# Sorted feed-forward in two sides by batches, with tiles of 256 rows, and routing in five pieces

## The chip, the cores and the metric

The kernel runs on one core of a Trainium2 chip. The metric is the device time of one execution in microseconds (us). The core has five engines that run their own instruction streams in order and meet through semaphores: TensorE (PE), VectorE (DVE), ScalarE (ACT), GpSimd (POOL) and SyncE (SP, which here only issues DMAs). The change was made to a kernel that had already been tuned.

## What is computed

The input is 8 batches of 1024 rows of 128 features, all in float32. The reference runs four stages, each with a layer norm in front and a residual behind it; here cut to what matters:

```python
x = x + attention(layernorm(x))
x = x + ffn(layernorm(x))          # stage 1 of the feed-forward below, k = 0
x = x + ssm(layernorm(x))          # causal convolution, a recurrence over the rows, a gate
x = x + ffn(layernorm(x))          # the same weights again, k = 1

def ffn(x):                        # N_EXPERTS 8, N_SHARED 1, TOP_K 2, FFN 128
    shared_out = swiglu(x @ sw1 + sb1) @ sw2 + sb2
    probs = softmax(x @ gate_w + gate_b)
    topk_probs, topk_idx = top_k(probs, 2)
    out_e = swiglu(x @ rw1[e] + rb1[e]) @ rw2[e] + rb2[e]       # for every expert e
    return shared_out + sum_e(out_e * cw[e])                    # cw: the two shares, else 0
```

So each row goes through the shared expert and through the two experts with its highest probabilities, and the two results are weighted by those probabilities.

## The kernel before

X, the residual stream of all 8192 rows, stays in SBUF (`X[P, 64, 128]`). Attention runs batch by batch (`attend`), the state space stage (SSM) too, in eight steps of 128 rows (`sequence`, t = 0 to 7). The feed-forward is not computed batch by batch but sorted:

- **Routing** of a batch runs beside the attention or SSM of the batches after it. `r_stats`, `r_power`, `r_mean` and `r_norm` normalise its rows into `xrow` (2 buffers), `r_turn`, `r_turned` and `r_logits` give the logits, and `r_chain` is a chain of 30 small DVE operations of which each waits for the one before it: choice of two experts, the two shares, and the place of each row among the rows of its expert (`pos`). `r_exp` on ACT and `r_ranks` on PE stand in the middle of it. A running count `run` goes from batch to batch.
- **Sorting**: `r_scatter` on POOL writes 128 rows per indirect DMA into `sorted_rows` in DRAM, one region per expert, two DMAs for each of the 8 row groups of a batch, so 16 a batch. `rows_shared` on SP copies the batch unsorted for the shared expert. In SSM the scatters of batch b-3 and b-2 stand at t = 0 to 2 and 4 to 7 of batch b.
- **Experts**: `experts(k)` on each engine goes through a fixed stream of tiles of 512 rows (`G4 = 4` groups of 128): 16 shared tiles, `NR_T` = 39 routed ones. 14 shared tiles come first; beside them the last two batches are routed (`rows_of_last`), then `tile_map` computes which rows and which expert each routed tile takes. SP then clears the rows behind the end of each expert (`tails_cleared`), waits until all scatters have landed, and starts the routed tiles (`rows_for`). For a routed tile SP reads two numbers from SBUF and issues two DMAs, 264 KB of rows and 257 KB of weights; PE transposes, multiplies by the two halves of the first weight (`e_hidden`) and by the second (`e_output`); ACT copies and applies silu; DVE gates (`e_gate`), adds the bias (`e_bias`) and finds where the rows go and with what share (`e_where`, 5 operations); ACT multiplies by the share (`e_share`, 4 operations of 128 columns); POOL scatters 4 times 128 rows into `expert_rows`, in token order. PE works two tiles ahead with `e_rows` and one ahead with `e_hidden`. `ybuf`, which POOL reads, has 3 buffers, rows and weights have 4.
- **Back to X**: `expert_rows` on SP loads one batch in token order (1 MB, 2 buffers `ycb`), and `combined` on DVE adds its two halves to X. For k = 0 the first three batches are combined before SSM starts, the others in it; for k = 1 all eight at the end, each followed by the store to the output.

The order on each engine is the order of the code. At the end of attention, PE and SP wait for `a_x`, the last write of X, before they start `experts(0)`, and for `m_x` before `experts(1)`.

## Time and profile before

| | |
|---|---|
| median of 3 runs | 1646.13 us (1643.37 to 1646.54) |
| the profiled execution | 1641.8 us |
| its span, first to last instruction | 1640.0 us |
| busy: PE, DVE, ACT, POOL | 1204.4, 971.2, 715.2, 864.0 us |
| indirect DMAs on POOL: into `expert_rows` | 312, 307.1 us |
| indirect DMAs on POOL: into `sorted_rows` | 256, 271.5 us |
| mean granted TensorE clock | 0.89 of full speed |

No engine is busy for the whole of it, and the shares are averages over stages with different limits: attention until about 400 us, the first expert stage to 702, SSM from there to 1291, the second expert stage to 1594, and then the loads, adds and stores at the end. So each stage has to be read by itself.

### The profile page before, as it was taken

To read this page: it belongs to the slowest core of one execution; us is meant where nothing else is said; L and a number is where in the kernel's file an instruction comes from. 1 tells how busy PE (TensorE), PEld (TensorE's weight loads), DVE (VectorE), ACT (ScalarE), POOL (GpSimd) and SP (SyncE) were. 2 spreads that over 40 slices of the span, in tenths; PEclk is the share of its full clock that TensorE was granted. 3 is DMA by queue.
4 is the path that set the end of the run, shared out by engine and by line. 5 is a ranking of instruction groups with operands and counts; after the bars stand their busy time and mean duration, and the time that the engine had idled before them with its cause. 6 is when DMAs were issued, how large, how long until landed. Compare 5 with 4: busy or idle time off the path is not lost. (4 is left out here: it accounts for less than half of the span.)

```text
span 1640.0 us, 24182 instructions
## 1 busy us (share of the span) xinstructions
PE 1204.4 (73%) x6780; PEld 956.3 (58%) x6780; DVE 971.2 (59%) x3134; ACT 715.2 (44%) x1627; POOL 864.0 (53%) x1000
## 2 busy tenths in 40 slices
PE   3998888987739766337988979788797873977620
PEld 3888777886526434226877757567676652644410
DVE  4668777774646333245678777777666564534314
ACT  2555555554416444324544535344353341644420
POOL 1013444544435777723454748576675634777760
PEclk9999999998969899758989989898897996999865
DMA  7100110112336555221210202112020235555518
GB/s 154 34 1 31 36 36 24 38 41 80 94 121 176 161 151 153 63 102 53 78 41 39 108 11 111 46 51 79 17 82 24 67 93 173 162 156 148 143 58 291
DMA packets 79896, 144.47 MB, mean 88 GB/s; under 512 B 16882, under 2 KB 37929, under 8 KB 76692
## 3 DMA queue, kind: packets, MB, share of 16 engines
q1 hardware_dynamic: 56236, 105.61, 20.9%
q0 software_dynamic: 18176, 34.14, 6.2%
q10 hardware_dynamic: 5352, 3.17, 1.1%
q8 instruction: 57, 0.93, 0.3%
q14 instruction: 75, 0.61, 0.1%
HBM read 91.45 MB, written 57.42 MB: 91 GB/s over the span
## 5 line engine op out<-in xcount | busy, mean ns | idle before, releaser
L469 POOL DMA_INDIRECT expert_rows<-AF,ids x312 | 307.1, 984 | 132.2 <-issue 71.7
L457 POOL DMA_INDIRECT sorted_rows<-xrow,pos x256 | 271.5, 1061 | 151.7 <-DVE pos L1393 81.9
L646 ACT ACTIVATE AF<-AF,shr 128x128 f32<-128x128 f32 x312 | 99.5, 389 | 171.8 <-DMA expert_rows<-AF,ids 171.8
L978 PEld LDWEIGHTS PS<-AF 128*128 128x128 f32 x624 | 81.5, 199 | 141.4 <-DVE AF L1463 125.6
L968 PE MATMUL PS<-AF 128*128 128x512 f32 x312 | 157.6, 630 | 0.0
L978 PE MATMUL PS<-AF 128*128 128x128 f32 x624 | 90.9, 291 | 88.1 <-DVE AF L1490 88.1
L1476 DVE TENSOR_SCALAR idf<-AF,mpf 128x4 f32<-128x4 f32 x78 | 20.4, 261 | 211.6 <-DMA expert_rows<-AF,ids 175.7
L1170 PE MATMUL PS<-wt,AF 128*128 128x256 f32 x512 | 133.7, 408 | 0.0
L1070 PE MATMUL PS<-AF 128*128 128x128 f32 x1024 | 126.1, 276 | 9.7 <-DVE AF L1640 9.7
L1070 PEld LDWEIGHTS PS<-AF 128*128 128x128 f32 x1024 | 122.0, 192 | 15.6 <-issue 13.3
L955 PE MATMUL PS<-mk,AF 128*128 128x128 f32 x440 | 75.9, 302 | 72.3 <-DMA AF<-sorted_rows 68.8
L627 ACT ACTIVATE AF<-PS 128x512 f32<-128x512 f32 x110 | 64.3, 584 | 124.2 <-PE PS L955 123.4
L1170 PEld LDWEIGHTS PS<-wt,AF 128*128 128x128 f32 x512 | 101.5, 209 | 13.8 <-issue 1.0
L718 ACT ACTIVATE AF<-PS,nbias 128x1024 f32<-128x1024 f32 x64 | 71.2, 1112 | 76.9 <-DVE nbias L1634 76.8
L955 PEld LDWEIGHTS PS<-mk,AF 128*128 128x128 f32 x440 | 58.8, 158 | 76.1 <-DMA AF<-sorted_rows 63.5
L1630 DVE TENSOR_REDUCE nmx<-PS 128x1 f32<-128x1024 f32 x64 | 78.2, 1222 | 41.6 <-PE PS L321 41.6
L556 POOL TENSOR_TENSOR xD<-y,xD 128x256 f32<-128x256 f32 x56 | 40.8, 728 | 106.2 <-DVE y L1819 106.2
L1083 PE MATMUL PS<-mk,AF 128*128 128x128 f32 x512 | 68.9, 279 | 25.4 <-ACT AF L730 20.4
L1805 DVE TENSOR_TENSOR_SCAN AF<-AF,eye 128x512 f32<-128x512 f32 x64 | 78.9, 1233 | 11.6 <-DMA AF<-decay_rows 11.6
L968 PEld LDWEIGHTS PS<-AF 128*128 128x128 f32 x312 | 58.5, 209 | 42.8 <-issue 41.1
L447 POOL TENSOR_TENSOR frs<-fve,half 128x8 f32<-128x8 f32 x16 | 26.5, 1656 | 104.6 <-DVE fve L1307 104.6
L1210 PEld LDWEIGHTS PS<-AF 128*128 128x128 f32 x512 | 75.9, 213 | 9.6 <-DVE AF L1812 5.3
(282 smaller groups left out, 3019.1 us busy)
## 6 DMA issues: line engine op xcount, KB each, us to landing
AF<-sorted_rows SPq DMA_DIRECT2D x110, 264.0 KB, 3.3
AF<-expert_weights SPq DMA_DIRECT2D x78, 257.0 KB, 2.8
ycb<-expert_rows SPq DMA_DIRECT2D x16, 1024.0 KB, 6.7
AF<-decay_rows SPq DMA_DIRECT2D x8, 2048.0 KB, 7.4
sorted_rows<-xrow SPq DMA_DIRECT2D x16, 528.0 KB, 2.8
expert_rows<-AF,ids POOLq DMA_INDIRECT x312
sorted_rows<-zeros SPq DMA_DIRECT2D x16, 264.0 KB, 2.4
X<-in_L_attn_a_Q_dram SPq DMA_DIRECT2D x8, 512.0 KB, 4.3
```

Source lines behind the costliest of these rows:

```text
L457: pool.indirect_dma_start(xs_dram, bass.IndirectOffsetOnAxis(ap=pos[:, par, t, n:n + 1], axis=0), xrow[:, par, t, :], None).then_inc(s["r_ ...
L469: pool.indirect_dma_start(y_dram, bass.IndirectOffsetOnAxis(ap=ids[:, i % 6, j:j + 1], axis=0), ybuf[:, i % 3, j * P:(j + 1) * P], None, b ...
L646: act.activation(ybuf[:, i % 3, c], yb1[:, q % 2, c], ACT.Copy, scale=shr[:, i % 6, j:j + 1]).then_inc(s["r_do"], 1)
L718: act.activation(Pr[:, t % 2, :], PS[:, 2 * (t % 2):2 * (t % 2) + 2, :], ACT.Exp, bias=nbias[:, t:t + 1], accum_out=lsum[:, t:t + 1]).then ...
L955: m = pe.transpose(PS[:, q % 2, j * P:(j + 1) * P], x[:, j, 0:D], ident)
L968: pe.matmul(PS[:, bank_h(k, q, j), :], w[:, j * F:(j + 1) * F], xTs[:, q % 2, :], start=True, stop=True).then_inc(s["r_dh"], 1)
L978: m = pe.matmul(PS[:, BANK_Y[k], c], gat[:, q % 2, c], w[:, 2 * F:2 * F + D], start=True, stop=True)
L1070: m = pe.matmul(PS[:, 6, 0:D], PT[:, t % 2, k * P:(k + 1) * P], vf[:, k, :], start=(k == 0), stop=(k == T - 1))
L1170: pe.matmul(PS[:, 2, 0:DI], xT2[:, par, c], wt[:, w, :], start=(w == 0), stop=(w == PAD))
L1210: m = pe.matmul(PS[:, 5, h * HD:(h + 1) * HD], MT[:, h, :], xdt[:, t % 2, h, :], start=False, stop=(h == H - 1))
L1630: dve.tensor_reduce(nmx[:, t:t + 1], PS[:, 2 * (t % 2):2 * (t % 2) + 2, :], AX.XY, ALU.max, negate=True).then_inc(s["a_nm"], 1)
L1805: dve.tensor_tensor_scan(Lx, dB[:, par, t * H:(t + 1) * H, :].rearrange("p h t -> p (h t)"), eye4[:].rearrange("p h t -> p (h t)"), 0.0, A ...
```

## The change

The sorted rows are kept in two sides. Side 0 holds the first `FIRST[k]` batches (6 for k = 0, 5 for k = 1), side 1 the rest; each has its own regions, counts and part of the tile map. A tile has 256 rows (`GJ = 2`), so that there are 32 shared and 78 routed tiles in a stage; 8 shared tiles come first (`LEAD`), and the others stand one after every two routed ones. The routed tiles of side 0 need only the batches of side 0. The routing of the last two batches, their scatters and the map of side 1 stand between tiles. `xrow` has three buffers. The waits of PE and SP for the end of attention are gone, and SP waits for the last decay scan (`m_L`) instead of the last X in SSM.

The shares are no longer sorted with the rows but kept in token order (`shares`). `e_share` is gone; `rows_scaled` on ACT multiplies the rows when they are back in `ycb`, 8 operations of 128 columns for each half batch. `ycb` has 4 buffers of half a batch. Rows outside a region are marked by the cleared rows themselves (`void`, with a far index), which leaves one operation in `e_where`. `r_chain` has 26 operations and `r_shares` 3; in SSM they stand in five pieces of 8, 5, 5, 4 and 4 at t = 0, 1, 3, 4 and 7, ahead of `gated`, and the scatters of batch b-3 stand singly in every step.

```diff
-            sp_.wait_ge(s["a_x"], 2 * B)
+            sp_.wait_ge(s["r_vd"], 16 * 2 * NE)
             experts(0)
...
             def experts(k):
                 for n in range(NQ):
+                    if n == 12:
+                        rows_shared(routed(k, B - 2))
+                    if n == 30:
+                        rows_shared(routed(k, B - 1))
                     if n == 6:
-                        rows_shared(routed(k, B - 2))
-                    if stream()[n] == ("r", 0):
-                        rows_shared(routed(k, B - 1))
-                        tails_cleared(k)
+                        tails_cleared(k, 0)
+                    if n == 44:
+                        tails_cleared(k, 1)
+                    for sd in range(2):
+                        if stream()[n] == ("r", tiles_of(k, sd)[0]):
+                            side_ready(k, sd)
                     rows_for(k, n)
                 all_scattered(k)
...
+            def rows_of_last(k, i):
+                if k == 0:
+                    if 2 <= i < 10:
+                        r_scatter(routed(k, B - 2), i - 2, i - 1)
+                    if 14 <= i < 22:
+                        r_scatter(routed(k, B - 1), i - 14, i - 13)
+                else:
+                    if i == 0:
+                        r_scatter(routed(k, B - 3), 0, 4)
+                    if 2 <= i < 6:
+                        r_scatter(routed(k, B - 3), i + 2, i + 3)
+                    if 8 <= i < 16:
+                        r_scatter(routed(k, B - 2), i - 8, i - 7)
+                    if 20 <= i < 28:
+                        r_scatter(routed(k, B - 1), i - 20, i - 19)
...
+            def rows_scaled(k, u):
+                c = k * 2 * B + u
+                act.wait_ge(s["r_yl%d" % (u % 4)], 16 * (c // 4 + 1))
+                act.wait_ge(s["r_sh"], 3 * (k * B + u // 2 + 1))
+                for t in range(HT):
+                    for n in range(2):
+                        y = ycb[:, u % 4, t, n, :]
+                        act.activation(y, y, ACT.Copy, scale=shares[:, n, u * HT + t:u * HT + t + 1]).then_inc(s["r_yc"], 1)
...
             def e_bias(k, n):
...
                 dve.wait_ge(s["r_dy"], q + 1)
-                reached(dve, s["r_do"], G4 * routed_until(k, n - 1))
-                reached(dve, s["r_sx"], shared_until(k, n - 1))
+                if what == "r":
+                    reached(dve, s["r_ys%d" % (i % 3)], 16 * GJ * (i // 3))
+                else:
+                    reached(dve, s["r_sx"], shared_until(k, n))
```

DVE's own `rows_of_last` calls `tile_map(k, 0)` at n = 0, the chain of batch 6 at n = 2 to 8, `r_stats` of batch 7 at n = 4, its chain at n = 20 to 25, and `tile_map(k, 1)` at n = 34.

On POOL, between attention and SSM, this stood before (L457 is `r_scatter`, L469 the scatter of results):

```order
63 L496 TENSOR_TENSOR nrm<-nrm,half 128x4
64 L457 DMA sorted_rows<-xrow,pos 78336x132 x6
65 L447 TENSOR_TENSOR frs<-fve,half 128x8
66 L457 DMA sorted_rows<-xrow,pos 78336x132 x32
67 L469 DMA expert_rows<-AF,ids 16384x128 x156
```

and this stands there after (L491 is `r_scatter`, L521 the scatter of results):

```order
63 L491 DMA sorted_rows<-xrow,pos 123392x130 x12
64 L550 TENSOR_TENSOR nrm<-nrm,half 128x4
65 L481 TENSOR_TENSOR frs<-fve,half 128x8
66 L521 DMA expert_rows<-AF,ids 16384x128 x4
67 L491 DMA sorted_rows<-xrow,pos 123392x130 x2
68 L521 DMA expert_rows<-AF,ids 16384x128 x2
69 L491 DMA sorted_rows<-xrow,pos 123392x130 x2
```

The 32 scatters of the last two batches have moved from ahead of the result scatters to between them, and 12 scatters of batch 5 stand ahead of attention's last norm.

On POOL in SSM, a step of a batch b of 3 or more, before (L561 carries the state, L556 joins it, L542 to L549 prepare the next rows):

```order
317 L542 TENSOR_TENSOR AF<-AF,dtv 128x256
318 L544 TENSOR_TENSOR xD<-AF,bc 128x256
319 L549 TENSOR_TENSOR xw<-AF,dec 128x256
320 L457 DMA sorted_rows<-xrow,pos 78336x132 x4
321 L532 TENSOR_TENSOR yrs<-yms,half 128x1
322 L542 TENSOR_TENSOR AF<-AF,dtv 128x256
```

and after (L611, L606 and L592 to L599 are the same operations):

```order
250 L582 TENSOR_TENSOR yrs<-yms,half 128x1
251 L491 DMA sorted_rows<-xrow,pos 123392x130
252 L592 TENSOR_TENSOR AF<-AF,dtv 128x256
253 L594 TENSOR_TENSOR xD<-AF,bc 128x256
254 L599 TENSOR_TENSOR xw<-AF,dec 128x256
255 L491 DMA sorted_rows<-xrow,pos 123392x130
256 L611 TENSOR_TENSOR hc<-AF,dec 128x256
257 L606 TENSOR_TENSOR xD<-y,xD 128x256
```

Groups of 2 and 4 scatters have become single ones on either side of the row preparation, in every step.

## Rows read from the trace of the kernel before

**Rows 1.** Page, costliest groups: line, operation, count | busy, mean ns | idle before, releaser
```profile
L469 POOL DMA_INDIRECT expert_rows<-AF,ids x312 | 307.1, 984 | 132.2 <-issue 71.7
L457 POOL DMA_INDIRECT sorted_rows<-xrow,pos x256 | 271.5, 1061 | 151.7 <-DVE pos L1393 81.9
...
L556 POOL TENSOR_TENSOR xD<-y,xD 128x256 f32<-128x256 f32 x56 | 40.8, 728 | 106.2 <-DVE y L1819 106.2
```

**Rows 2.** Busy time by stretches; columns as in the first line
```profile
core 0: us, PE busy (x) PEld busy (x) DVE busy (x) ACT busy (x) POOL busy (x), PEclk, DMA share, GB/s
404.00:502.50 98.50, 60.81 (x294) 41.20 (x293) 54.90 (x162) 32.30 (x57) 33.53 (x33) 0.82 0.36 114
502.50:600.00 97.50, 77.99 (x368) 50.09 (x366) 46.25 (x152) 51.60 (x127) 74.63 (x76) 0.95 0.57 160
703.00:750.30 47.30, 21.25 (x68) 15.43 (x68) 21.09 (x78) 19.00 (x39) 7.58 (x10) 0.60 0.35 133
824.30:888.20 63.90, 58.47 (x327) 49.81 (x327) 48.48 (x146) 32.79 (x89) 30.06 (x47) 0.92 0.13 51
888.20:955.60 67.40, 60.13 (x329) 49.92 (x328) 53.22 (x164) 32.90 (x89) 43.57 (x59) 0.92 0.18 68
955.60:1170.70 215.10, 174.39 (x983) 144.94 (x982) 157.06 (x485) 98.34 (x267) 145.07 (x189) 0.93 0.16 58
1291.10:1393.30 102.20, 63.08 (x302) 42.84 (x303) 54.89 (x162) 33.22 (x58) 41.02 (x42) 0.82 0.41 127
1594.50:1640.00 45.50, 0.00 (x0) 0.00 (x0) 19.57 (x16) 0.00 (x0) 0.04 (x1) 0.50 0.82 277
```

**Rows 3.** POOL in order of time: start, us, line, operation, idle before
```profile
394.22 1.04 POOL L496 TENSOR_TENSOR nrm<-nrm,half 128x4 f32<-128x4 f32 x1 [1.60 <-DVE nrm L1657]
...
482.79 0.96 POOL L457 DMA_INDIRECT sorted_rows<-xrow,pos  x1 [0.30 <-issue]
502.50 0.99 POOL L469 DMA_INDIRECT expert_rows<-AF,ids  x1 [18.76 <-ACT AF L646]
...
701.96 0.98 POOL L469 DMA_INDIRECT expert_rows<-AF,ids  x1 [0.30 <-issue]
```

**Rows 4.** SP's DMA issues in order of time, start of the routed tiles
```profile
471.73 9.13 SPq L358 DMA_DIRECT2D sorted_rows<-zeros  x8
...
487.09 0.35 SPq L385 DMA_DIRECT2D AF<-expert_weights  x1
488.21 0.34 SPq L377 DMA_DIRECT2D AF<-sorted_rows  x1
489.31 0.34 SPq L385 DMA_DIRECT2D AF<-expert_weights  x1
489.75 1.48 SPq L377 DMA_DIRECT2D AF<-sorted_rows  x2
```

**Rows 5.** DVE in order of time, first and last operation of `tile_map`
```profile
464.33 0.16 DVE L1407 TENSOR_TENSOR nev<-run,consts 128x8 f32<-128x8 f32 x1
...
470.66 0.06 DVE L1440 MEMSET turn<- 128x1 f32 x1
```

**Rows 6.** PE in order of time, `e_output` of two tiles in a row
```profile
495.29 1.05 PE L978 MATMUL PS<-wsh,AF 128*128 128x128 f32 x8
...
498.34 1.05 PE L978 MATMUL PS<-AF 128*128 128x128 f32 x8
```

**Rows 7.** Chain of waits in the second expert stage, the longest and a short landing of scatters
```profile
1485.36 2.09 DMA expert_rows<-AF,ids
...
1547.20 5.24 DMA expert_rows<-AF,ids
```

**Rows 8.** ACT in order of time, `e_share` of one tile
```profile
560.65 1.28 ACT L646 ACTIVATE AF<-AF,shr 128x128 f32<-128x128 f32 x4 [1.50 <-DMA expert_rows<-AF,ids]
```

**Rows 9.** DVE at the end, first adds of the third and of the last batch
```profile
1610.77 1.23 DVE L1516 TENSOR_TENSOR X<-X,ycb 128x1024 f32<-128x1024 f32 x1 [5.18 <-DMA ycb<-expert_rows]
...
1633.85 1.23 DVE L1516 TENSOR_TENSOR X<-X,ycb 128x1024 f32<-128x1024 f32 x1 [2.19 <-DMA ycb<-expert_rows]
```

More of the change, by code:

```diff
@@ L268, in routed, with rows_out, side, tiles_of @@
                 return None
-            return k, b, k * B + b, (k * B + b) % 2, (k * B + b) // 2
-        def stream():
-            order = [("s", g) for g in range(NG - 2)]
-            r, g = 0, NG - 2
-            while r < NR_T:
-                order += [("r", n) for n in range(r, min(r + 2, NR_T))]
-                r += 2
-                if g < NG:
+            return k, b, k * B + b, (k * B + b) % 3, (k * B + b) // 3
+        def rows_out(c, par):
+            return len([i for i in range(c) if i % 3 == par])
+        def side(k, b):
+            return int(b >= FIRST[k])
+        def tiles_of(k, sd):
+            first = 2 * FIRST[k] * S // GT + NE - 1
+            return (0, first, NR_T)[sd:sd + 2]
+        def stream():
+            order = [("s", g) for g in range(LEAD)]
+            g = LEAD
+            for r in range(NR_T):
+                order.append(("r", r))
+                if r % 2 == 1 and g < NG:
                     order.append(("s", g))
@@ L447, in r_power, with r_scatter @@
                 pool.tensor_tensor(frs[:], fve[:], half[:], ALU.pow).then_inc(s["r_rs"], 1)
-            def r_scatter(r, first, end):
+            def r_scatter(r, first, end, of=(0, 1)):
                 k, b, c, par, uses = r
-                if first == 0:
+                if first == 0 and of[0] == 0:
                     pool.wait_ge(s["r_ps"], c + 1)
@@ L508, in attend @@
                 if b >= 2:
-                    r_scatter(routed(0, b - 2), 2, 5)
+                    r_scatter(routed(0, b - 2), 2, T if last else 6)
                 norm_power(b, 1)
@@ L886, in sequence @@
                         r_norm(r, 4 * (t - 3), 4 * (t - 2))
+                    if t in (2, 5) and b + 3 < B:
+                        rows_scaled(0, 2 * (b + 3) + (t == 5))
                 if last:
@@ L895, in _ @@
             softplus_exp(0)
+            rows_scaled(0, 3)
             last_tap(0, 0, 0)
@@ L904, in _ @@
             rows_norm(1, 1)
+            rows_scaled(0, 4)
+            rows_scaled(0, 5)
             batches(act, sequence)
             experts(1)
+            for u in range(2 * B):
+                rows_scaled(1, u)
         @block.tensor
@@ L975, in e_output @@
                 reached(pe, s["r_db"], q)
-                for j in range(G4):
+                for j in range(GJ):
                     c = slice(j * P, (j + 1) * P)
@@ L1437, in tile_map @@
-                dve.wait_ge(s["r_mi"], k * 4 + 3)
-                dve.tensor_scalar(faraway[:], faraway[:], FAR, None, ALU.mult).then_inc(s["r_mi"], 1)
-                dve.wait_ge(s["r_mi"], k * 4 + 4)
+                then(dve.tensor_tensor(pe3[:, 0], by_tile(no), by_expert(ends), ALU.is_ge))
+                dve.tensor_reduce(mp[:, 0, :], pe3[:, 0], AX.X, ALU.add).then_inc(s["r_mi"], 1)
+                then(dve.tensor_tensor(pe3[:, 1], pe3[:, 0], by_expert(tiles), ALU.mult))
+                then(dve.tensor_reduce(mp[:, 1, :], pe3[:, 1], AX.X, ALU.add))
@@ L1912, in _ @@
             experts(1)
-            for b in range(B):
-                combined(1, b)
+            for u in range(2 * B):
+                combined(1, u)
 _INS = ['L0_attn_a_Q', 'L0_attn_a_rot_w', 'L0_attn_a_scale', 'L0_attn_a_bias', 'L0_attn_b_W_in',
```

468 lines of the change are left out of this document (233 added, 235 removed).

## The prediction

> **What bounds the kernel now.** I read the list of costliest groups first, then busy time by stretches cut at the stage borders, then the order in time on single engines at the borders.
>
> The two groups at the top are indirect DMAs on POOL [rows 1]. POOL is busy for only 53% of the span, but in the expert stages it is the clock: from the first result scatter at 502.50 us to the last at 701.96 there are 156 scatters, 155 steps in 199.46 us, 1.287 us each, and the idle time before one is 0.30 us of issue, not a wait [rows 3]. In 502.5 to 600 POOL's 76 operations fill 74.6 us of busy time and some 23 us of issue, all of it; PE is busy 78 of 97.5 us [rows 2]. So the expert stages cost POOL's count of scatters times 1.287 us, as long as the others keep up.
>
> Ahead of each stands a stretch in which POOL does little: 404 to 502.5 us, POOL busy 33.5 of 98.5, and 1291.1 to 1393.3 us, 41.0 of 102.2 [rows 2]. There the last batches are routed and scattered, and only then does SP clear the tails (8 issues in 9.13 us from 471.73), load the first tile at about 486 [rows 4], and 16.5 us later POOL starts [rows 3]. That lead-in is what the change attacks.
>
> In SSM a batch takes 63.9 us without scatters, 67.4 with some, and then 215.1 / 3 = 71.7 with a full set [rows 2]. PE's busy time does not grow with it (58.5, 60.1, 58.1 a batch), POOL's does (30.1, 43.6, 48.4). PE is the floor at 58 to 60.
>
> **First expert stage.** The number of result scatters stays: 78 tiles of 2 against 39 of 4, 156. Only their start moves. What has to come first now: attention's last norm on POOL stood at 394.22 [rows 3]; 6 more scatters ahead of it put it at about 392.6 + 6 × 1.26 = 400.2, 6 us later (0.96 + 0.30 us a scatter [rows 3]; it had waited 1.6 us, since 392.6). DVE's last adds follow to 403.5. That delay is nearly paid for by the rows of the shared tiles, which no longer wait for it. Then `tile_map(0, 0)`: 6.4 us before [rows 5], fewer and smaller operations now, I take 4.5, and two gates and a bias of 256 columns ahead of it, 1.5 us: done at 409.5. SP clears 8 tails, 9.1 us [rows 4], to 419; the last must land, 2.5 us; then rows and weights at 1.1 us an issue, five issues until the third tile's rows are on their way, 3 us to land, and hidden and output products, bias: first result scatter at about 433, against 502.5. PE sits half idle there, so its clock will be at the lower of its two levels (1.2 GHz) for part of it, which I count as 1 to 2 us in the 433.
>
> From there POOL has 156 + 32 = 188 scatters, since those of the last two batches are now among them: 433.3 + 188 × 1.287 = 675.3. Before, the same sum ends at 703. **28 us less**, if POOL never starves.
>
> Do the others keep up at 2.57 us for a routed tile and 5.15 for two with a shared one between?
> - PE: one tile of 512 rows takes 498.34 − 495.29 = 3.05 us when PE is the limit [rows 6], so 256 rows 1.52, three of them 4.6 of 5.15. Its clock was 0.95 there [rows 2].
> - SP: an issue with a number read from SBUF takes 1.10 to 1.14 us, one without 0.44 [rows 4]. Two routed tiles and a shared one are 4 × 1.12 + 0.44 = 4.95 of 5.15. Before it was the same 4.95 in 10.3. This is the thinnest cover; in the last 30 tiles it is 2.24 of 2.57. The second clearing, 9.1 us at n = 44, falls where POOL does four scatters a tile (5.15 us) and has four loaded tiles in front of it, so it is hidden.
> - `ybuf`: `e_bias` of tile i now waits until the scatters of i − 3 have landed. Landings in the chain take 2.09 to 5.24 us [rows 7], 28 of them 3.0 on average. The loop is 2.57 + 3.0 + 0.5 for the bias = 6.1 us of the 3 × 2.57 = 7.7 there are.
> - ACT and DVE have fewer and shorter operations: `e_share` was 1.28 us a tile [rows 8].
> - DMA: twice the weights, 257 KB each 2.57 us instead of 5.15: 50 GB/s on top of 160, and the busy share of the DMA engines goes from 0.57 [rows 2] to some 0.75.
>
> None is late by these numbers, two are near. I take 5 us for the places where one slips (chain pieces on DVE, SP waiting for DVE at n = 30): **−23 us**, bounds −28 and −5.
>
> The result scatters land in 2.09 to 5.24 us with the DMA engines about half busy [rows 2, 7], and the change makes them busier. The Trainium skill, "DMA: Bandwidth & Descriptors", section "Latency and other measured facts", gives the access time of HBM as 0.2 us on average and 2 us at high load. If every landing grew by those 1.8 us, the `ybuf` loop would be an estimated 7.9 us instead of 6.1, 0.07 us a tile over POOL's 2.57, some 10 us in both stages; by the rows it stays hidden. The second rival is that mechanism with prices from rows.
>
> **Between the stages.** 703 to 750.3 us is a chain: load, adds, norms, softplus, first taps, decay rows [rows 2]. ACT gets 48 operations of `rows_scaled` in it. Four such operations take 1.28 us [rows 8], so eight about 2.5. Two sets lie ahead of the first `rows_norm`, covered by smaller loads; two more delay the copies behind it, and DVE's order gets norms of batch 1's second half ahead of the taps (4.2 us where 2.5 stood); two more and 2.8 us of adds sit behind the first scan. Sum: 2.5 + 2.5 + 1.7 + 2.8, less 1.5 for the half loads, **+8 us**; bounds +2 (hidden, ACT was busy 19 of 47 us) and +12.
>
> **SSM.** A step takes about 8 us. With 2 scatters in every step POOL has 30.1 / 8 = 3.8 + 2.6 = 6.4 us of work in 8, and the idle time it had before joining, 106.2 / 56 = 1.9 us [rows 1], takes one of them. The 67.4 us batch is the nearest row to this: it had 10 scatters in twos and the whole chain. I take 66.5 us for the five batches with scatters and 65.5 for the one before: 3 × (71.7 − 66.5) + 2 × 3 for the last two + 1.9 = 23.5. `rows_scaled` stands at t = 2 and 5 of five batches, 10 × 2.5 us on an ACT that is busy 33 of 64 us: I charge 4. Adds are about the same work, chain pieces 2 operations fewer. **−19 us**, bounds −35 (all at 63.9) and +5 (no gain, `rows_scaled` half exposed).
>
> **Second expert stage.** The loads start at the last scan, about 5 us before the end of SSM. `tile_map` is then done at 1300.5, by the same 23.8 us as above the first scatter comes at 1324, and with 8 of the 48 sorting scatters already out, 156 + 40 = 196 remain: 1324 + 252.3 = 1576.6, against 1594.5. −18, and 4 for slips: **−14**, bounds −18 and 0.
>
> **Tail.** 45.5 us now at 277 GB/s and a DMA share of 0.82 [rows 2]; a batch every (1633.85 − 1610.77) / 5 = 4.62 us [rows 9]. Now ACT scales 16 halves at 2.5 us, 40, that is 5.0 a batch, plus the load of the first half 4, last adds 1.4 and store 4: 49.4. **+4**, bounds 0 and +8.
>
> **Sum**: −23 + 8 − 19 − 14 + 4 = −44. The span 1640 becomes 1596, the execution 1641.8 becomes 1598. The median of the runs is 4.3 us above that execution, so 1602.
>
> **Rivals.**
> 1. SSM gains nothing. For it: the path in a step also goes through DVE and PE, the pieces of the chain now stand ahead of `gated`, for which PE waits, and ACT gets more. Against it: the 67.4 us batch. −44 + 19 + 5 = −20: 1626.
> 2. Landings set the tile. If they average 5.2 us instead of 3.0 (the longest row as the rule, with the DMA share at 0.75), the loop is 8.3 us for 3 tiles, 2.77 a tile, 0.2 × 156 = 31 more, of which a third is hidden where POOL sorts: −44 + 21 = −23: 1623.
> 3. Slower: SP becomes the bound. It issues in order, and the weights of tile i wait for the bias of i − 4. Each such wait that SP cannot spend ahead adds to 4.95. With 0.6 us a routed tile lost, a pair takes 6.15 and the last tiles 2.85: 24 × 1.0 + 30 × 0.3 = 33 us a stage, 66 in all, less the 9 already allowed, and more in the lead-ins: +13 to +20: 1662. It decides from 44 / 156 = 0.28 us over 2.57 on average, 2.85 us a tile.
> 4. The lead-in doesn't shrink, as tiles of side 0 still wait for something late. The order shows no such wait. 1640.
>
> **Chances.** The sum as forecast (1575 to 1618) 0.56; rivals 1 and 2 0.14 each; rival 3 0.08; rival 4 0.02; better than 1575 0.06. The range takes in all but rivals 3 and 4 and the low end: 1572 to 1638. 0.2%, 3.3 us, is about what a measurement of this kernel can tell from no change. Faster by more 0.88, within 0.03, slower 0.09.
>
> **What would show it.** First result scatter near 433 and last near 680, steps of 1.29 us between; the second stage's last near 1547 (1581 less the 34 us gained by then); SSM batches near 66.5 us and POOL never on the chain for more than one scatter; ACT back to back in the tail. I am wrong if POOL waits for DVE's bias between result scatters (rivals 2, 3; SP's issues without gaps tell which), if the batches stay at 70, or if the first result scatter comes after 450.

## The result and the profile after

| | before | after |
|---|---|---|
| median of 4 runs each, on one chip | 1646.34 us (1643.37 to 1649.61) | 1626.47 us (1621.39 to 1634.48) |
| the profiled execution | 1641.8 us | 1621.39 us |
| its span | 1640.0 us | 1619.5 us |

The ratio is 0.9877, with a 95% interval of 0.985 to 0.9904: about 20 us faster, where 44 were forecast. Cut at events that both traces have, the 20.5 us between the two spans come from here:

| stretch | before | after | difference | forecast |
|---|---|---|---|---|
| start to last result scatter, k = 0 | 702.0 | 673.9 | -28.1 | -23 |
| to the first decay scan | 48.3 | 55.0 | +6.7 | +8 |
| first to last decay scan (SSM) | 533.9 | 537.5 | **+3.6** | **-19** |
| to last result scatter, k = 1 | 309.4 | 302.7 | -6.7 | -14 |
| to the end | 46.4 | 50.4 | +4.0 | +4 |

The cuts are not quite those of the forecast: it booked the adds that stand behind the first scan, 2.8 us, under the second row, while here they fall into SSM. And SSM is two things. Its first batch took 66.3 us from scan to scan where it had taken 57.6 (+8.7), and the seven others together 471.2 instead of 476.3 (-5.1).

The costliest groups on the page of after, which answer to [rows 1]:

```profile
L521 POOL DMA_INDIRECT expert_rows<-AF,ids x312 | 307.2, 985 | 105.8 <-issue 81.0
L491 POOL DMA_INDIRECT sorted_rows<-xrow,pos x256 | 259.6, 1014 | 98.4 <-issue 62.5
...
L606 POOL TENSOR_TENSOR xD<-y,xD 128x256 f32<-128x256 f32 x56 | 40.8, 728 | 105.6 <-DVE y L1867 105.6
```

The work of POOL is what it was. L606, the joining of the state (L556 before), waits as long for DVE as ever: the second wait that the forecast wanted to use up is still there.

POOL in order of time, after, at the edges of both expert stages (to be read beside [rows 3]):

```profile
430.56 1.03 POOL L521 DMA_INDIRECT expert_rows<-AF,ids  x1 [6.30 <-DVE AF L1538]
...
673.85 0.97 POOL L521 DMA_INDIRECT expert_rows<-AF,ids  x1 [0.30 <-issue]
...
1304.63 1.65 POOL L481 TENSOR_TENSOR frs<-fve,half 128x8 f32<-128x8 f32 x1 [31.37 <-DVE fve L1357]
1306.46 1.03 POOL L491 DMA_INDIRECT sorted_rows<-xrow,pos  x1 [0.18 <-issue]
...
1316.64 1.00 POOL L521 DMA_INDIRECT expert_rows<-AF,ids  x1 [0.30 <-issue]
...
1569.09 0.98 POOL L521 DMA_INDIRECT expert_rows<-AF,ids  x1 [0.30 <-issue]
```

The first stage starts its results at 430.56 us (forecast 433) and runs 187 steps in 243.3 us, 1.301 each, with the waits for biases in it. The second starts them late, 50.3 us after the last scan at 1266.36.

Busy time by stretches of after, columns as in [rows 2]: the first expert stage, the gap to SSM, SSM from the second batch's first scan to the last scan, the second expert stage, the tail:

```profile
430.50:673.90 243.40, 181.23 (x1021) 153.35 (x1020) 117.20 (x352) 88.89 (x208) 182.11 (x188) 0.92 0.67 188
673.90:728.80 54.90, 22.21 (x68) 15.95 (x68) 19.48 (x75) 32.35 (x87) 6.98 (x9) 0.58 0.29 102
795.15:1266.36 471.21, 398.57 (x2211) 338.47 (x2211) 359.11 (x1025) 237.59 (x649) 293.77 (x397) 0.91 0.14 51
1316.60:1569.10 252.50, 184.70 (x1020) 158.25 (x1020) 116.12 (x342) 88.91 (x208) 192.50 (x196) 0.91 0.64 181
1570.00:1616.00 46.00, 0.00 (x0) 0.00 (x0) 21.38 (x31) 37.92 (x128) 0.08 (x1) 0.50 0.85 268
```

In SSM, PE is busy 398.57 of 471.21 us: some 73 us of it is waiting. What it waits for tells the case. What PE waited for in SSM, second batch's first scan to last scan, kernel before (line waited <- by whom: us in total, times, longest):

```profile
PE PS L1206 <- POOL xD L556: 44.6, 16, 7.0
PE PS L1220 <- DVE y L1819: 17.7, 18, 3.0
PE PS L1181 <- ACT AF L820: 6.2, 9, 1.5
```

The same view of after:

```profile
PE PS L1239 <- issue: 54.1, 43, 2.6
PE PS L1231 <- ACT AF L862: 16.4, 12, 2.8
PE PS L1256 <- POOL xD L606: 2.4, 3, 0.8
```

The change did what it was to do: the wait for POOL's groups of four scatters fell from 44.6 to 2.4 us, and the 17.7 us for DVE's `y` are gone too. In their place stand one that hardly existed, 54.1 us ahead of L1239 (`state_rows`), and 10 us more for ACT (L1231, L1181 before). The view gives L1239 no releaser ("issue"). In the code `state_rows` waits for three semaphores, among them `m_y4`, which `gated` on DVE (L1883) signals, and in the trace each of its 42 waits of more than 0.3 us ended within 0.4 us behind a `gated`. DVE and PE in the sixth batch of after, first piece of the chain:

```profile
1078.97 0.21 DVE L1379 TENSOR_TENSOR lgr<-PS,bc 128x64 f32<-128x64 f32 x1
...
1081.58 0.22 DVE L1397 TENSOR_REDUCE g<-lgr 128x8 f32<-128x64 f32 x1
1081.76 0.43 DVE L1883 TENSOR_TENSOR yb<-PS,AF 128x256 f32<-128x256 f32 x1
```

```profile
1078.60 1.00 PE L1260 MATMUL PS<-AF 128*128 128x64 f32 x8
...
1080.11 0.60 PE L1245 MATMUL PS<-AF 128*128 128x256 f32 x2
1082.29 0.30 PE L1239 MATMUL PS<-mk,AF 128*128 128x128 f32 x1 [1.58 <-issue]
```

PE had delivered what `gated` reads at 1079.6 (L1260). DVE was in the eight operations of the chain until 1081.8 and gated then; PE ran out of other work at 1080.7 and stood until 1082.29, 0.1 us after `gated` ended at 1082.19. All this makes theory A (DVE's routing work ahead of `gated` holds the step), which the runs test against B (the single scatters hold POOL back) and C (ScalarE's scaling does).

### The profile page after: what moved, and what is told of

It reads as the page before. It is cut to its first block and busy times, and to the rows that moved or that the text cites. A ratio compares the mean times of both kernels' runs of the same rounds, so it can differ in the third digit from the quotient of the medians.

```text
span 1619.5 us, 27320 instructions
## 1 busy us (share of the span) xinstructions
PE 1226.8 (76%) x7220; PEld 1055.8 (65%) x7220; DVE 1008.4 (62%) x3184; ACT 753.3 (47%) x1791; POOL 864.8 (53%) x1002
## 5 line engine op out<-in xcount | busy, mean ns | idle before, releaser
L521 POOL DMA_INDIRECT expert_rows<-AF,ids x312 | 307.2, 985 | 105.8 <-issue 81.0
L491 POOL DMA_INDIRECT sorted_rows<-xrow,pos x256 | 259.6, 1014 | 98.4 <-issue 62.5
L683 ACT ACTIVATE AF<-PS 128x256 f32<-128x256 f32 x220 | 84.2, 383 | 312.0 <-PE PS L1006 310.7
L1019 PE MATMUL PS<-AF 128*128 128x256 f32 x624 | 176.5, 409 | 3.9 <-ACT AF L683 3.6
L1006 PE MATMUL PS<-mk,AF 128*128 128x128 f32 x440 | 95.1, 301 | 81.2 <-DMA AF<-sorted_rows 80.9
L1220 PE MATMUL PS<-wt,AF 128*128 128x256 f32 x512 | 149.4, 444 | 0.0
L1120 PE MATMUL PS<-AF 128*128 128x128 f32 x1024 | 126.2, 277 | 6.1 <-DVE AF L1686 6.1
L1538 DVE TENSOR_TENSOR AF<-PS,AF 128x256 f32<-128x256 f32 x156 | 65.6, 420 | 97.5 <-DMA expert_rows<-AF,ids 93.0
L1515 DVE SCALAR_TENSOR_TENSOR AF<-PS,AF 128x256 f32<-128x256 f32 x156 | 75.2, 482 | 78.5 <-ACT AF L690 59.4
L1220 PEld LDWEIGHTS PS<-wt,AF 128*128 128x128 f32 x512 | 111.0, 228 | 17.5 <-issue 1.0
L1029 PE MATMUL PS<-AF 128*128 128x128 f32 x624 | 100.7, 286 | 24.2 <-DVE AF L1538 24.1
L606 POOL TENSOR_TENSOR xD<-y,xD 128x256 f32<-128x256 f32 x56 | 40.8, 728 | 105.6 <-DVE y L1867 105.6
L677 ACT ACTIVATE ycb<-ycb,shares 128x128 f32<-128x128 f32 x256 | 76.7, 388 | 33.8 <-DMA ycb<-expert_rows 33.8
L1133 PE MATMUL PS<-mk,AF 128*128 128x128 f32 x512 | 67.4, 275 | 24.9 <-ACT AF L772 19.8
```

The source lines that it names most:

```text
L491: pool.indirect_dma_start(xs_dram, bass.IndirectOffsetOnAxis(ap=pos[:, par, t, n:n + 1], axis=0), xrow[:, par, t, :], None).then_inc(s["r_ ...
L521: pool.indirect_dma_start(y_dram, bass.IndirectOffsetOnAxis(ap=ids[:, i % 6, j:j + 1], axis=0), ybuf[:, i % 3, j * P:(j + 1) * P], None, b ...
L677: act.activation(y, y, ACT.Copy, scale=shares[:, n, u * HT + t:u * HT + t + 1]).then_inc(s["r_yc"], 1)
L683: act.activation(xTs[:, q % 2, :], PS[:, q % 2, 0:GT], ACT.Copy).then_inc(s["r_de"], 1)
L1006: m = pe.transpose(PS[:, q % 2, j * P:(j + 1) * P], x[:, j, 0:D], ident)
L1019: pe.matmul(PS[:, bank_h(k, q, j), 0:GT], w[:, j * F:(j + 1) * F], xTs[:, q % 2, :], start=True, stop=True).then_inc(s["r_dh"], 1)
```

## The experiments

Times are medians of 4 runs where an interval is given, else one run. Stages are read from one profile each. The one used most is **SSM rest**, the time from the second batch's first scan to the last scan. It was 476.3 us in before and 471.2 (after), 474.9, 477.4 and 481.4 in the four kernels that leave SSM as the change has it or only drop scaling: a spread of 10 us, with after the lowest. Nearly all of it is TensorE's busy time for the same matmuls (398.6 to 407.0 us); what is left, TensorE's **idle time**, was 72.0 to 74.4 us in the four. So idle time tells small differences better, and stands in a table behind x15_two_pieces.

**x1_behind.** All of the routing's DVE work behind the scan and the norm:

```diff
-                    if p and t in (0, 1, 3, 4, 7):
...
-                    if p and t == 4:
-                        r_shares(p)
-                    if r and t == 2:
-                        r_stats(r)
-                    if t in (3, 7) and b + 3 < B:
-                        combined(0, 2 * (b + 3) + t // 7)
                     gated(n, t)
...
                         norm_half_3(b + 2, t - 5)
+                    if p and t in (0, 1, 3, 4, 7):
...
+                        combined(0, 2 * (b + 3) + t // 7)
```

(the six lines of `r_chain`, `r_shares`, `r_stats` and `combined` are the same in both places)

> The changed kernel, with one difference in SSM: what VectorE does for the routing in a step (the pieces of the chain, the shares, the statistics and the adds of the next halves) stands behind the decay scan and the norm of the step, where the kernel before had it, instead of ahead of the gating. Theory A (VectorE's routing work ahead of the gating delays what TensorE waits for): from the first to the last decay scan 510 to 520 us instead of 537.5, the execution near 1600. Theory B (single scatters in every step hold GpSimd back): no change, 537 us and 1621 to 1626. Theory C (ScalarE's scaling of the loaded rows holds the step back): no change either.

1607.84 us, ratio to before 0.9775 (0.9738 to 0.9811), against 0.9877 of the change. First to last scan 519.1 us, SSM rest 457.1. The wait ahead of L1239 is 2.2 us. Theory A holds in size; B and C, which expected nothing, don't explain the loss alone.

**x7_before_ahead.** The converse: the kernel before, with its two pieces of the chain put ahead of `gated` (and gone from behind the scan).

```diff
+                    if p and t in (0, 3):
+                        r_chain(p, (0, 13)[t // 3], (13, RN + 1)[t // 3], 3)
                     gated(n, t)
```

> The kernel before, with one difference: the two pieces of the routing chain that VectorE does in a batch of SSM stand ahead of the gating of their step instead of behind its decay scan. Theory A (work of VectorE ahead of the gating delays what TensorE waits for): each of the seven batches with a chain grows by 3 to 6 us, 15 to 35 us in all, 1660 to 1680. Theories B and C (scatters, scaling) expect no change from this place: 1643 to 1649.

1698.41 us, ratio 1.0311 (1.0263 to 1.0358): slower by 52 us, more than expected. First to last scan 584.4 us, 50.5 more. Six batches of SSM have a chain, the third to the eighth (not seven, as I expected): they grew by 47.5 us, 7.9 each, and the 30 operations of a chain are 6.9 us of work in the trace of before (sixth batch). That does not mean that the work is paid for one to one. In SSM rest, 46.6 us longer, PE was idle 22.4 us more (98.0 instead of 75.6), and its 2213 matmuls took 24.1 us more (424.9 instead of 400.7), at a granted clock of 0.84 instead of 0.91. About half is waiting, half slower matmuls; whether the clock fell because PE waited more was not tested apart. In before `state_rows` accounts for 0.7 us of what PE waited for; here (SSM rest):

```profile
PE PS L1189 <- issue: 41.1, 12, 4.1
PE PS L1206 <- POOL xD L556: 41.0, 11, 7.0
```

L1189 is `state_rows` in this numbering. The wait moved in with the chain and came on top of the one for POOL. The Trainium skill ("PSUM — Partial Sum Buffer", section "Engine vs sequencer instructions") says that the queues of ScalarE, VectorE and GpSimd are strict first in, first out. The trace agrees: in after `gated` could read its input from 1079.6 us and began at 1081.76, behind the last operation of the chain's piece.

**x4_no_scale.** After without `rows_scaled` for k = 0 (16 groups of 8 copies, 10 of them in SSM's steps), with the adds waiting for the loads instead.

> The changed kernel without ScalarE's scaling of the rows that SSM loads (80 groups of 8 copies): the results of the first feed-forward are added unscaled, so that part of the computation is left out. Theory A (VectorE's routing work ahead of the gating holds SSM back): from first to last decay scan at most 8 us less than 537.5, since batches with and without this scaling take nearly the same time. Theory C (the scaling holds the step back): 15 to 20 us less there. Between the stages both expect 3 to 8 us less than 55.0, which is what the scaling was forecast to cost there.

1620.14 us. SSM rest 474.9, PE idle 72.0 us in it against 72.6, first to last scan 540.7: nothing gained, theory C is out. Last result scatter to first scan 49.8 instead of 55.0: of the 6.7 us lost between the stages 5.2 are this scaling.

**x2_chain_behind.** Only `r_chain` and `r_shares` behind; statistics and adds stay ahead of `gated`.

> The changed kernel with only the pieces of the routing chain and the shares moved behind the decay scan and the norm; statistics and adds of the next halves stay ahead of the gating. In x1_behind all three moved and SSM took 519.1 us from first to last scan instead of 537.5. If every us of VectorE ahead of the gating costs alike, the chain, about 7 us a batch in seven batches, against 2.8 us of adds in five and 2.4 us of statistics in seven, carries about 11 of the 18 us: 526. If the adds, which wait for loaded and scaled rows, are what delays the gating, it gains less than 5 us: 533 or more.

1599.44 us, SSM rest 448.3: the chain carries the whole of it, where I had expected 11 of 18 us. PE's waits in SSM rest:

```profile
PE PS L1239 <- issue: 19.7, 20, 1.7
PE PS L1231 <- ACT AF L862: 17.3, 11, 2.8
PE PS L1270 <- DVE y L1867: 12.1, 13, 1.7
```

The 19.7 us that stay are mostly those of statistics (9.5 us at t = 2) and adds. Putting these behind too (x1_behind) removes them, but there PE waits 30.2 us at L1270 for DVE's `y`: they have to stand somewhere, and that place is no better.

**x9_scatters_behind and x13_scatters_only.** Both scatters of a step behind POOL's scaled rows, on x1_behind and on the change itself:

```diff
-                    if b >= 3:
-                        r_scatter(routed(1, b - 3), t, t + 1, (0,))
                     if not (last and t == T - 1):
                         scaled_rows(*follow(b, t, par))
                     if b >= 3:
-                        r_scatter(routed(1, b - 3), t, t + 1, (1,))
+                        r_scatter(routed(1, b - 3), t, t + 1)
```

> x1_behind with one difference in SSM: both sorting scatters of a step stand behind GpSimd's scaled rows, instead of one ahead of it and one behind. Theory B in what is left of it (a scatter ahead of the scaled rows holds the step back): batches 3 to 7 lose 1 us a step, up to 40 us in the five, and then 500 us or less from first to last scan. If GpSimd has slack in a step, within 4 us of 519.1; slower, if the two now delay the first product of the next step.

1594.42 us, SSM rest 451.7 against 457.1: within 10 us, so not told apart by this. First to last scan it is 511.7 against 519.1, between the two answers I had expected. The one timed run lies 11 us below the lowest of x1_behind's four, on another chip; whether this edit gains something on x1_behind stays open.

> The changed kernel with only this difference: both sorting scatters of an SSM step stand behind GpSimd's scaled rows. With the routing chain still ahead of the gating, VectorE should hold the step, and GpSimd's place matter little: 534 to 538 us from first to last scan if A is the whole reason for the missing gain; 530 or less if the scatter ahead of the scaled rows costs in its own right, as the 7 us in x9_scatters_behind say.

1606.93 us, first to last scan 522.7, SSM rest 455.9, 15 us under the lowest of the four that leave the scatters where the change has them. So theory B is not out, against what I expected under A: with the chain ahead of `gated`, a scatter ahead of `scaled_rows` does cost. PE's largest wait there:

```profile
PE PS L1237 <- issue: 42.9, 41, 2.5
```

It is the same wait as in after (L1237 is `state_rows`), a fifth smaller. The loss is not one of DVE alone.

**x14_chain_and_scatters.** Both, and nothing else. What was open is whether they are two costs or one.

> The changed kernel with both edits in SSM and none elsewhere: the routing chain and the shares behind the decay scan, both scatters of a step behind the scaled rows. Counted from the second batch's first scan to the last scan, the changed kernel takes 471 us, with the chain alone moved 448, with the scatters alone moved 456. If they are two separate costs, the two edits together give 471 - 23 - 15 = 433. If both take away the same loss (a step waits for the later of VectorE and GpSimd, and TensorE is the floor under both), they give about what one gives, 445 to 455, and the whole execution 1592 to 1600.

1600.55 us, ratio 0.9727 (0.9683 to 0.9772), SSM rest 453.9, where two separate costs would give 433. They are two ways to take away one loss. By PE's idle time this is plainer: 12.9 us less than after for the scatters, 15.5 for the chain, 12.2 for both. PE's waits are now spread over all three engines:

```profile
PE PS L1229 <- ACT AF L860: 20.4, 12, 3.2
PE PS L1237 <- issue: 17.2, 18, 1.7
PE PS L1254 <- POOL xD L606: 11.0, 14, 1.2
```

How a place on POOL can take away a loss on DVE is in the records. In after, at the end of the fifth batch and the start of the sixth, single operations of the chain are long where POOL works on tensors at the same time:

```profile
1068.68 0.62 POOL L594 TENSOR_TENSOR xD<-AF,bc 128x256 f32<-128x256 f32 x1
1068.82 1.09 DVE L1430 TENSOR_SCALAR dcol<-xrow 128x8 f32<-128x8 f32 x1
...
1080.06 0.62 POOL L611 TENSOR_TENSOR hc<-AF,dec 128x256 f32<-128x256 f32 x1
1080.10 0.67 DVE L1387 SCALAR_TENSOR_TENSOR lgr<-lgr,rank 128x64 f32<-128x64 f32 x1
```

The same two in x13_scatters_only, where the scatter's place keeps POOL's tensor operations out of their way:

```profile
1067.48 0.17 DVE L1428 TENSOR_SCALAR dcol<-xrow 128x8 f32<-128x8 f32 x1
...
1078.68 0.22 DVE L1385 SCALAR_TENSOR_TENSOR lgr<-lgr,rank 128x64 f32<-128x64 f32 x1
```

The first eight operations of the chain in the sixth batch took 2.8 us in after and 2.0 here. In SSM rest of after 41 of the chain's operations took 0.5 us or more, and 40 of them lay beside a tensor operation of POOL; in x13_scatters_only there are 21 such, in x2_chain_behind 14, in x14 6, in before 5. The work of the chain is 56.1 us in after and 42.6 in x13_scatters_only, 13.5 less, beside 12.9 us less idle time of PE. So the change made the chain longer, and put it where its length counts; either edit takes something off that.

**x15_two_pieces.** As x2_chain_behind, with the chain in the two pieces of before (the edit against x2_chain_behind).

```diff
-                    if p and t in (0, 1, 3, 4, 7):
-                        r_chain(p, {0: 0, 1: 8, 3: 13, 4: 18, 7: 22}[t], {0: 8, 1: 13, 3: 18, 4: 22, 7: RN + 1}[t], 3)
+                    if p and t in (0, 3):
+                        r_chain(p, (0, 13)[t // 3], (13, RN + 1)[t // 3], 3)
```

> x2_chain_behind (routing chain and shares behind the decay scan), but the chain in the two pieces of the kernel before (13 and 16 operations, at the first and the fourth step) instead of five of 4 to 8. If the place of the routing in the step is what counts, and not the five pieces, this stays within 5 us of x2_chain_behind (448 us from the second batch's first scan to the last). If the short pieces carry the gain, the fourth step grows again by some 3 us in each of seven batches: 465 or more.

1608.65 us, ratio 0.9772 (0.9728 to 0.9816), SSM rest 463.8: between the two answers. By that profile five pieces are worth 15 us against two; by the timed runs, against x14 (which differs in the scatters too), 8, with intervals that overlap. But PE was idle only 1.3 us more than in x2_chain_behind; the other 14 are its matmuls, at a granted clock of 0.91 instead of 0.95. So the pieces' own worth in waiting is not shown to be more than a microsecond or two. I had expected the fourth step to grow: the fifth did. The mean length of the eight steps of a batch (scan to scan, fourth to seventh batch), worked out from the scans in the traces:

```
                  t=0   t=1   t=2   t=3   t=4   t=5   t=6   t=7   us
before            8.6  10.2  16.3   6.9   9.1   7.1   8.1   5.3
after            11.4   9.7   8.4   9.6  11.6   5.9   7.8   7.8
x2_chain_behind   8.8   8.5   9.4   8.4  10.3   8.0   7.7   6.1
x15_two_pieces    9.8   9.8   8.6   8.5  12.2   6.8   7.8   6.1
x7_before_ahead  12.6  11.3  16.3  11.7  10.3   5.8   8.1   5.3
```

This is how the gain was lost in these four batches. After wins 7.9 us at t = 2, where four scatters stood in a row, and loses 2.8, 2.7, 2.5 and 2.5 at t = 0, 3, 4 and 7, four of the five steps that have a piece of the chain.

SSM rest in PE's busy and idle time, with the busy time of `r_chain` on DVE (26 operations a batch, in before and x7_before_ahead 30):

| | SSM rest | PE busy | PE idle | chain on DVE |
|---|---|---|---|---|
| before | 476.3 | 400.7 | 75.6 | 41.5 |
| x7_before_ahead | 522.9 | 424.9 | 98.0 | 48.3 |
| after | 471.2 | 398.6 | 72.6 | 56.1 |
| x1_behind | 457.1 | 397.4 | 59.7 | 44.9 |
| x2_chain_behind | 448.3 | 391.1 | 57.1 | 42.3 |
| x13_scatters_only | 455.9 | 396.2 | 59.7 | 42.6 |
| x14_chain_and_scatters | 453.9 | 393.6 | 60.4 | 37.0 |
| x15_two_pieces | 463.8 | 405.5 | 58.4 | 36.3 |

Five kernels with edits in SSM lie at 57 to 60 us of idle time and don't differ by more than the profiles can tell: x11_four_both below has x14's SSM and was idle 52.5.

**x5_first.** The second expert stage: all scatters of batch 5 ahead of the power step for which POOL waits 31.37 us.

```diff
             def experts(k):
+                if k == 1:
+                    r_scatter(routed(k, B - 3), 0, T)
                 r_power(routed(k, B - 1))
```

(the 16 are gone from `rows_of_last`, where they stood)

> The changed kernel, with one difference at the start of the second expert stage: all 16 scatters of batch 5 stand ahead of the power steps of batch 7's routing on GpSimd, instead of 4 ahead of it and the rest among those of batch 6. In the trace of the changed kernel GpSimd waits 31.4 us there for VectorE's statistics of the last half, and the first result scatter comes at 1316.6 us, 50.3 us after the last decay scan. If the scatters fill that wait, 12 scatters of 1.28 us, up to 15 us, come off the stage, and the first result scatter comes no later: 1606 to 1611. If the start is set by something else (the tails, the loads, the bias), the scatters only change their place and GpSimd starves behind them: within 3 us of the changed kernel.

1625.97 us, ratio 0.987 (0.9828 to 0.9912), that of the change. Last scan to last result scatter 299.6 instead of 302.7. POOL had sorted by 1304.8 in that trace and then starved:

```profile
1318.61 1.68 POOL L481 TENSOR_TENSOR frs<-fve,half 128x8 f32<-128x8 f32 x1 [13.80 <-DVE fve L1355]
1326.28 1.03 POOL L519 DMA_INDIRECT expert_rows<-AF,ids  x1 [5.99 <-DVE AF L1536]
```

**x6_both.** x1_behind and x5_first together.

> The two edits of x1_behind and x5_first together. In x5_first GpSimd was done with batch 5's scatters 21 us ahead of the first bias, so what starts the stage is not GpSimd but the chain of SyncE behind the tile map (8 tails, rows, weights). If that is right, the second edit adds 2 to 4 us to the first, as it did alone by the stage (299.6 against 302.7 us from the last scan to the last result scatter): 1603 to 1606. If GpSimd's place were the bound once SSM is short, 10 us: 1598.

1601.75 us, ratio 0.9737 (0.9699 to 0.9775), not told apart from x1_behind by the intervals. Last scan to last result scatter 298.0.

**x8_map_first.** x6_both with the map as DVE's first work of the stage:

```diff
             def experts(k):
+                if k == 1:
+                    tile_map(k, 0)
                 e_where(k, 0)
...
-                if n == 0:
+                if n == 0 and not (k == 1):
                     tile_map(k, 0)
```

> x6_both with one more difference: in the second expert stage VectorE makes the tile map of side 0 as its first work, ahead of the gates and bias of the first shared tiles, instead of behind the first bias. Theory D (the lead-in is bound by the chain tile map, 8 tails, rows, weights on SyncE): the tails start 6 to 8 us earlier (about 14 us after the last scan instead of 20.6), and the first and the last result scatter come 5 to 7 us earlier than in x6_both: 1597 to 1600. Theory E (the first bias waits for the work of the shared tiles or of the statistics instead): within 2 us of x6_both.

1590.22 us, ratio 0.9661 (0.9623 to 0.9699). SP's issues in after, where the last scan was at 1266.36, and in x8_map_first, where it was at 1254.22:

```profile
1286.99 8.01 SPq L373 DMA_DIRECT2D sorted_rows<-void  x8
1295.11 3.49 SPq L395 DMA_DIRECT2D AF<-sorted_rows  x3
1299.37 0.34 SPq L403 DMA_DIRECT2D AF<-expert_weights  x1
```

```profile
1268.53 8.45 SPq L373 DMA_DIRECT2D sorted_rows<-void  x8
1277.10 3.21 SPq L395 DMA_DIRECT2D AF<-sorted_rows  x3
1281.07 0.34 SPq L403 DMA_DIRECT2D AF<-expert_weights  x1
```

The tails start 14.3 us after the last scan instead of 20.6. First result scatter 40.1 us after it (48.0 in x6_both), last 288.3 (298.0): theory D, the lead-in is the chain of map, tails, rows and weights. The whole execution came out 7 us better than the 1597 to 1600 I expected.

**x10_four and x11_four_both.** Chain behind, scatters behind, batch 5's scatters first, map first; in the second kernel the map first in both stages.

> The changed kernel with the four edits that gained: the routing chain and the shares (alone) behind the decay scan, both scatters of an SSM step behind the scaled rows, batch 5's scatters ahead of the power steps, the tile map of the second expert stage first. If the parts add, SSM takes 505 to 512 us from first to last scan (514.7 with the first alone, 7 less for the second) and the second expert stage 288 from the last scan to the last result scatter: 1577 to 1585. If the scatters' place had gained only where statistics and adds stood behind too, SSM stays at 515: 1586.

1587.62 us, ratio 0.9665 (0.964 to 0.9689). Last scan to last result scatter 287.1, as expected. First to last scan is 520.3 us, above the 505 to 512 and the 515 I expected: SSM rest is 454.0, that of x14_chain_and_scatters, and the first batch took 66.2.

> x10_four with the tile map first in the first expert stage as well. Theory D (the lead-in is bound by tile map, tails, rows, weights): the last result scatter of the first stage comes 3 to 7 us earlier than 674 to 678 us. Against it: there GpSimd waited only 10 us for biases, so that at most those 10 can go, and where VectorE isn't behind with the shared tiles the map doesn't come earlier: no change.

1582.35 us, ratio 0.9642 (0.9617 to 0.9668), not told apart from x10_four by the intervals. In the first stage the map now begins 1.1 us after the last adds of attention have begun, instead of 3.7; the tails start at 403.60 against 405.62 in x10_four and the first result scatter at 429.44 against 431.25. But the stage ends at 673.9 against 674.6: what its start gained is within what two profiles differ by at its end, less than the 3 to 7 us that theory D would have. Both kernels beat the change and the kernel before.

**x12_tail_unscaled.** After with 12 of the 16 halves of the tail unscaled.

> The changed kernel without ScalarE's scaling of 12 of the 16 halves in the tail (those results of the second feed-forward are added unscaled, so that part of the computation is left out). The forecast's term for the tail was +4 us because ScalarE, at 8 copies a half, becomes its clock. If that is the reason, the tail goes back from 47.7 us to 43 or less, as before the change (42.8, at a DMA share of 0.82). If the loads and stores are the clock, it stays within 1.5 us of 47.7.

1614.95 us; last result scatter to last add 40.7 us instead of 47.7. ScalarE sets the pace of the tail. In after it scaled from 1575.27 to 1615.34 us with 2.2 us of gaps in all; the first two stretches:

```profile
1575.27 14.12 ACT L677 ACTIVATE ycb<-ycb,shares 128x128 f32<-128x128 f32 x48 [16.02 <-DMA ycb<-expert_rows]
1590.05 9.46 ACT L677 ACTIVATE ycb<-ycb,shares 128x128 f32<-128x128 f32 x32 [0.66 <-DMA ycb<-expert_rows]
```

At 40.7 us the tail is also 2.1 below the 42.8 of before. It differs in loads of half a batch instead of whole ones, which may be the reason; it was not tested alone.

## Why the prediction was half right

The direction and the range were right and the size was not: 44 us forecast, 20 measured. By its own steps:

- **First expert stage, -23.** Measured -28.1. First result scatter 430.56 (forecast 433), last 673.85 (680). A step took 1.301 us on average instead of 1.287, 2.6 us in 187 steps, so half of the 5 us allowed for slips was used, and the start came 2.4 earlier. DVE, ACT, PE and SP keep up with tiles of 256 rows.
- **Between the stages, +8.** Measured +6.7, of which ScalarE's scaling is 5.2 (x4_no_scale). The measured stretch ends at the first scan, and 2.8 of the 8 us were adds behind it, so this fits less well than it looks.
- **SSM, -19: the step that failed.** It was read from a batch with grouped scatters and the chain behind `gated`, and its 67.4 us were taken as "the nearest row". That row says what POOL's load costs in a step, and nothing of what it costs to put 26 operations of DVE ahead of `gated`. The sum booked the pieces as "2 operations fewer", by their work and not by their place; rival 1 had the mechanism in a half sentence and gave it 0.14. Nor did their work shrink: the chain's operations are 56.1 us in SSM rest of after and 41.5 in before. PE waited 54.1 us ahead of L1239 in exchange for 42.2 less behind POOL and 17.7 less behind DVE's `y`. Moved behind the scan, the chain gives 23 us back (x2_chain_behind, SSM rest, against the 471.2 of after), and 28 against before. The sum also took the first batch as unchanged, and it grew by 8.7 us: some 4.5 of it are the longer second step described at the end, and 2.8, by the forecast's own figure, the adds booked elsewhere. From first to last scan x2_chain_behind takes 514.7 us, 19.2 under before. That is the number forecast, but as a larger gain in seven batches less a loss in the first, which the sum did not have.
- **Second expert stage, -14.** Measured -6.7. The first result scatter was to come 39.9 us after the last scan (1324 against 1284.15) and came at 50.3. Two parts of the sum were wrong. The map was to be ready 16.4 us after the scan and SP began to clear at 20.6, because DVE had the gates and the bias of the first shared tiles ahead of it (L1465, the first operation of the map, at 1282.04, 15.7 us after). And the 8 scatters counted as already out stood behind the power step, which waited 31.37 us for DVE: 1306.46 to 1316.3. The first routed bias began at 1311.09, 5 us before POOL came to it. The first part is shown by x8_map_first, worth 8 us at the first result scatter; the second alone (x5_first) gave 1.6. In the first stage the result scatters start without any sorting ones behind the power step.
- **Tail, +4.** Measured +4.0, for the reason given (x12_tail_unscaled).

**Rivals.** Rival 1 (SSM gains nothing, 1626) came out to the microsecond, but its sum left the other terms as forecast; they missed by -5 and +7, which nearly cancel. Rival 2 (landings set the tile): the chain of waits of after has 17 landings of 2.12 to 5.52 us, 3.4 on average [rows 7 had 2.09 to 5.24], at a DMA share of 0.67 and 0.64. A short and the longest of them:

```profile
1382.66 2.76 DMA expert_rows<-AF,ids
...
1473.13 5.52 DMA expert_rows<-AF,ids
```

The mean moved from 3.0 to 3.4 us where the Trainium skill ("DMA: Bandwidth & Descriptors", "Latency and other measured facts") would let the access time of HBM grow by 1.8 under high load; at this load the trace shows a quarter of that. With 3.4 the loop of three tiles is 6.5 us of the 7.7 there are, and POOL's steps were 1.301 and 1.295 us in the two stages: the landings did not set the tile. Rival 3 (SP the bound, slower) and rival 4 (the lead-in doesn't shrink) are refuted by 673.85 and 430.56.

**What stays open.** That chain and scatters are one loss is shown by the sums (453.9, not 433; idle time 60.4) and by the lengths of the chain's operations, not by a run that changes these lengths alone. Half of the loss in x7_before_ahead and most of the value of five pieces against two (15 us in one profile, 8 in timed runs that differ in the scatters too) came with a lower granted clock, and what lowered it was not tried. Why the second step of SSM takes 8.7 or 13.2 us (below) was not tried.

## What to carry to other kernels

In a loop in which several engines hand one another the same step, small work has a price by its place more than by its length: behind the operation for which another engine waits it is mostly covered, ahead of it much of it counts (in the kernel before, 6.9 us of DVE work in each of six batches made them 7.9 us longer, about half of it waiting and half slower matmuls). So for every moved operation ask what is queued behind it on its own engine, who waits for that, and what the other engines do at that moment: beside POOL's tensor operations the chain's own operations grew from 0.2 to as much as 1.1 us. And when a stage is made to start earlier, follow the whole chain of its first tile; filling an engine's wait there (x5_first) gains nothing if that engine isn't the last link.

## What the runs showed of the hardware

One step of SSM comes in two lengths, and TensorE's granted clock goes with it. Busy time by stretches, first and second step of SSM (scan to scan), in after and in x12_tail_unscaled, whose program is the same up to there; the third number from the end is the granted clock:

```profile
728.84:737.34 8.50, 3.13 (x15) 3.13 (x16) 6.70 (x10) 0.77 (x2) 3.45 (x4) 0.59 0.24 87
737.34:750.50 13.16, 13.16 (x57) 11.62 (x57) 6.05 (x18) 5.36 (x13) 3.57 (x6) 0.62 0.00 1
```

```profile
727.87:736.60 8.73, 3.13 (x15) 3.13 (x16) 6.93 (x10) 1.51 (x5) 3.81 (x4) 0.64 0.30 101
736.60:745.30 8.70, 8.70 (x58) 7.89 (x58) 6.26 (x19) 5.59 (x14) 3.57 (x6) 0.97 0.00 1
```

PE is busy for the whole of the second step in both. In after it is granted 0.62 of full speed, close to the lower of its levels (0.50 is 1.2 GHz), in the other 0.97, close to the upper (2.4 GHz), after a first step in which it was busy for the same 3.13 us. That is 4.5 us from one event. Some profiles of this study have the long step and some the short one, of kernels whose code is the same there (x10_four 66.2 us for the first batch, x11_four_both 61.2), so a difference of 5 us between two single executions of this kernel says nothing.

In SSM rest of after, the mean operation of the routing chain on DVE took 0.52 us when a tensor operation of POOL ran at the same time (70 operations) and 0.24 us when none did (82). The shapes differ between the two groups, but the same operation shows it too: `dcol<-xrow`, 128x8, took 1.09 us beside POOL's L592 to L599 and 0.17 where none of them ran.
